# A cross-attention and mixture-of-experts kernel: order of the seam between attention and the shared feed-forward, and the engine that casts its activations

### What does this kernel compute?

```python
q_prime = relu(einsum('bhnd,fd->bhnf', q, Wqf)); k_prime = relu(einsum('bhnd,fd->bhnf', k, Wkf))
kv = einsum('bhnf,bhne->bhfe', k_prime, v); qkv = einsum('bhmf,bhfe->bhme', q_prime, kv)
out = qkv / (qk_sum + 1e-08)                      # then out @ Wo.T + bo
x = x + attention(layernorm(x), ctx, ctx, mask)
xt = layernorm(x).reshape(T, D)
top_p, top_i = top_k(softmax(xt @ gate_w), 2)
for k in range(2):
    pos = cumsum(onehot(top_i[:, k]))[...] - 1    # place in the expert's queue
    h = gelu(buf @ w1 + b1); y = h @ w2 + b2 + gelu(buf @ wd) @ wu
    out = out + y[e, pos] * keep * top_p[:, k]
sh = gelu(xt @ sw1 + sb1) @ sw2 + sb2 + gelu(xt @ swd) @ swu
x = x + out + 0.2 * sh
```

### What was edited?

The last batch's attention product (attend) moves ahead of the first logits on TensorE. The first router round, the output projection of the batch before and the transposes of the last batch's outputs follow one group of the shared feed-forward. The groups of the first chunk then run with only places(0) between them, up to the adapter, before the last batch's outputs are turned back and projected. The shared output's second half for the first chunk, formerly after the last logits, stands around them. The high halves of the shared activations of these two chunks are cast on ScalarE behind each GELU (cast_groups, semaphore h_cast), except those of the adapter; VectorE keeps the subtraction (shared_low_groups). PSUM banks of the seam are assigned by a list, and VectorE's and ScalarE's lists are reordered to match. The experts' and the tail's code is the same except for the count that a semaphore is compared with.

```diff
@@ -89,20 +89,21 @@
         if b < 1:
             qkv, to, tb, wo = [], [], [], []
         if last:
-            order += kf + qkv + qf + kv + to + tkv + tb + t2 + [("lg", 0, 0)] + wo + [("tlg", 0, 0)]
-            order += [("qkv", b, 0), ("qkv", b, 1), ("pos", 0, 0)]
-            drained += kf + qf + to + tkv + tb + t2 + wo + [("tlg", 0, 0), ("pos", 0, 0)]
+            order += kf + qkv + qf + kv + to + tkv + tb + t2 + [("qkv", b, 0), ("qkv", b, 1)]
+            drained += kf + qf + to + tkv + tb + t2
         else:
             tx, k, v, q = ([(stage, b + 1, 0)] for stage in ("tx", "k", "v", "q"))
             order += kf + qkv + qf + kv + tx + to + v + tkv + tb + k + q + t2 + wo
             drained += kf + qf + to + tx + v + tkv + tb + k + q + t2 + wo
-    bank = [n % 8 for n in range(len(order) - 1)] + [5]
-
-    seam = [("to", B - 1, 0), ("to", B - 1, 1), ("tb", B - 1, 0), ("t2", B - 2, 0), ("wo", B - 1, 0), ("lg", 1, 0),
-            ("tlg", 1, 0), ("pos", 1, 0), ("t2", B - 1, 0), ("lg", 2, 0), ("tlg", 2, 0), ("pos", 2, 0)]
-    order += seam
-    drained += [g for g in seam if g[0] != "lg"]
-    bank += [5 + (n + 1) % 3 for n in range(len(seam))]
+    bank = [n % 8 for n in range(len(order))]
+
+    seam = (("lg", 0, 0, 5), ("wo", B - 2, 0, 6), ("tlg", 0, 0, 7), ("to", B - 1, 0, 3), ("to", B - 1, 1, 4), ("pos", 0, 0, 5),
+            ("tb", B - 1, 0, 6), ("t2", B - 2, 0, 7), ("wo", B - 1, 0, 5), ("lg", 1, 0, 7), ("tlg", 1, 0, 6), ("pos", 1, 0, 7),
+            ("t2", B - 1, 0, 5), ("lg", 2, 0, 6), ("tlg", 2, 0, 7), ("pos", 2, 0, 5))
+    order += [g[0:3] for g in seam]
+    bank += [g[3] for g in seam]
+    drained += [("tlg", 0, 0), ("wo", B - 2, 0), ("pos", 0, 0), ("to", B - 1, 0), ("to", B - 1, 1), ("tb", B - 1, 0), ("t2", B - 2, 0),
+                ("wo", B - 1, 0), ("tlg", 1, 0), ("pos", 1, 0), ("t2", B - 1, 0), ("tlg", 2, 0), ("pos", 2, 0)]
     return order, bank, drained
 
 
...
@@ -341,7 +343,7 @@
 
         def wait_bank(eng, bank):
 
-            wait_finished(eng, [ORDER[n] for n in range(LAST_ATT) if BANK[n] == bank][-1])
+            wait_finished(eng, [ORDER[n] for n in range(len(ORDER)) if BANK[n] == bank][-1])
 
         block = stack.enter_context(nc.Block())
...
@@ -764,19 +766,25 @@
                     eng.wait_ge(ad_ld, 16)
                     a.activation(sdn_hi[:, :, :, :], down_copies(), ACT.Copy).then_inc(ad_hi, 1)
                     a.activation(sup[:, :], raw_ad[0:AP3, KD * RANK:AD], ACT.Copy).then_inc(ad_hi, 1)
+            def cast_groups(body, ms):
+
+                for m in ms:
+                    gelu_groups(body, [m], S, shared_bias)
+                    eng.wait_ge(gelu_done, body * NG + m + 1)
+                    a.activation(h_hi[:, m, 0:S], h32[m][:, 0:S], ACT.Copy).then_inc(h_cast, 1)
+
+            a.activation(warm[:, :], bcol[:, 0:1], ACT.Gelu)
+            outputs_copy(B - 1)
+            cast_groups(0, range(1))
             logits_copy(0)
             shared_weights_hi(B - 1)
-
-            a.activation(warm[:, :], bcol[:, 0:1], ACT.Gelu)
-            outputs_copy(B - 1)
-            gelu_groups(0, range(2), S, shared_bias)
+            cast_groups(0, range(1, 7))
             ln2_apply(B - 2)
-            gelu_groups(0, range(2, 3), S, shared_bias)
+            cast_groups(0, range(7, MH))
             turned_hi("tb", o_hi, B - 1)
             normed_hi(B - 2)
-            gelu_groups(0, range(3, 6), S, shared_bias)
+            gelu_groups(0, range(MH, NG), S, shared_bias)
             logits_copy(1)
-            gelu_groups(0, range(6, 8), S, shared_bias)
 
             def expert_hi(e, q):
 
@@ -806,14 +814,15 @@
 
 
             ln2_apply(B - 1)
-            gelu_groups(0, range(8, NG), S, shared_bias)
+            cast_groups(1, range(1))
             normed_hi(B - 1)
-            gelu_groups(1, range(1), S, shared_bias)
+            cast_groups(1, range(1, 2))
             logits_copy(2)
-            gelu_groups(1, range(1, 3), S, shared_bias)
+            cast_groups(1, range(2, 3))
             expert_hi(0, 0)
             expert_hi(0, 1)
-            gelu_groups(1, range(3, NG), S, shared_bias)
+            cast_groups(1, range(3, MH))
+            gelu_groups(1, range(MH, NG), S, shared_bias)
             down_hi(0)
 
             eng.wait_ge(z_ready, 2)
@@ -1137,12 +1146,7 @@
             turn_key_values(b)
             turn_back(b - 1)
             turn_normed(b - 2)
-            logits(0)
-            attention_out(b - 1)
-            turn_logits(0)
             attend(b)
-            places(0)
-
 
             def hidden(body, ms, n, wh, wl, dh, dl, mh, ml):
 
@@ -1188,36 +1192,38 @@
 
 
             eng.wait_ge(w_lo[0], 1)
-            shared_hidden(0, 0, range(2))
+            shared_hidden(0, 0, range(1))
+            logits(0)
+            attention_out(B - 2)
+            turn_logits(0)
             turn_outputs(B - 1)
-            shared_hidden(0, 0, range(2, 4))
+            shared_hidden(0, 0, range(1, 3))
+            places(0)
+            shared_hidden(0, 0, range(3, 4))
+            eng.wait_ge(w_lo[1], 1)
+            shared_hidden(0, 0, range(4, MH))
+            eng.wait_ge(ad_lo, 2)
+            shared_hidden(0, 0, range(MH, NG))
             turn_back(B - 1)
             turn_normed(B - 2)
-            eng.wait_ge(w_lo[1], 1)
-            shared_hidden(0, 0, range(4, 6))
             attention_out(B - 1)
             logits(1)
-            shared_hidden(0, 0, range(6, 7))
-            turn_logits(1)
-            shared_hidden(0, 0, range(7, 8))
-
             for q in range(2, 4):
                 eng.wait_ge(w_lo[q], 1)
             shared_out(0, 0, 0, 0)
-            eng.wait_ge(ad_lo, 2)
-            shared_hidden(0, 0, range(8, NG))
+            turn_logits(1)
+            shared_out(0, 0, 1, 0)
+            shared_hidden(1, 1, range(1))
             places(1)
-            shared_out(0, 0, 1, 0)
+            shared_hidden(1, 1, range(1, 2))
             turn_normed(B - 1)
-            shared_hidden(1, 1, range(1))
+            shared_out(0, 0, 0, 1)
             logits(2)
-            shared_hidden(1, 1, range(1, 2))
+            shared_out(0, 0, 1, 1)
             turn_logits(2)
-            shared_hidden(1, 1, range(2, 3))
-            shared_out(0, 0, 0, 1)
+            shared_hidden(1, 1, range(2, 4))
             places(2)
-            shared_out(0, 0, 1, 1)
-            shared_hidden(1, 1, range(3, NG))
+            shared_hidden(1, 1, range(4, NG))
 
             def rows_in(e, par, seen):
 
...
+                for m in ms:
+                    eng.wait_ge(h_cast, body * MH + m + 1)
+                    low(h_lo[:, m, 0:S], h32[m][:, 0:S], h_hi[:, m, 0:S]).then_inc(h_split, 1)
+
+            def shared_low_adapter(body):
+
+                src = h32[MH]
+                eng.wait_ge(gelu_done, body * NG + NG)
+                v.tensor_copy(a_st[:, 0:S], src[0:AP3, 0:S]).then_inc(h_hi_done, 1)
+                eng.wait_ge(h_hi_done, body + 1)
+                mid = slice(RANK, 2 * RANK)
+                low(a_st[mid, 0:S], src[mid, 0:S], a_st[mid, 0:S]).then_inc(h_split, 1)
 
             def add_shared(c, n, tts):
 
@@ -1565,30 +1583,36 @@
                     tok = res[:, TT * c + tt, :]
                     v.scalar_tensor_tensor(tok, ps[3 + tt][:, 0:D], 0.2, tok, ALU.mult, ALU.add).then_inc(sh_evac, 1)
 
-            split_groups(0, range(1), S)
+            shared_low_groups(0, range(1))
+            choose(0)
+            shared_low_groups(0, range(1, 2))
+            attention_sum(B - 2)
+            slots(0)
             divide(B - 1)
-            split_groups(0, range(1, 2), S)
+            ln2_factors(B - 2)
+            shared_low_groups(0, range(2, 5))
             turned_low("tb", o_lo, o_hi, B - 1)
             normed_low(B - 2)
-            split_groups(0, range(2, 4), S)
+            shared_low_groups(0, range(5, 7))
             attention_sum(B - 1)
-            split_groups(0, range(4, 5), S)
             choose(1)
+            shared_low_groups(0, range(7, MH))
             ln2_factors(B - 1)
-            split_groups(0, range(5, 8), S)
+            shared_low_adapter(0)
             slots(1)
+            shared_low_groups(1, range(1))
             normed_low(B - 1)
-            split_groups(0, range(8, NG), S)
-            split_groups(1, range(1), S)
+            shared_low_groups(1, range(1, 2))
+            add_shared(0, 0, [0])
             choose(2)
-            split_groups(1, range(1, 2), S)
+            shared_low_groups(1, range(2, 3))
             slots(2)
-            add_shared(0, 0, [0])
             add_shared(0, 0, [1])
 
             v.tensor_tensor(z[:, :, :], lg[:, :, :], top[:, :, 0:1].to_broadcast([P, NT, E]), ALU.subtract).then_inc(z_ready, 1)
```

More of the change, by code:

```diff
@@ L258, in build_program @@
         g1_full, gelu_done, h_hi_done, h_split = sem("g1_full"), sem("gelu_done"), sem("h_hi_done"), sem("h_split")
+        h_cast = sem("h_cast")
         sh_full, sh_evac = sem("sh_full"), sem("sh_evac")
```

(11 more changed lines are left out.)

### Where does the old version spend its time?

How to read it: one execution, slowest core, us unless ns; L and a number is a source line. 1 busy time by engine, 2 the same in 40 slices (tenths; PEclk the granted TensorE clock), 3 DMA queues, 4 the chain that set the end, 5 groups by cost and what they waited for, 6 DMA issues and landing times.

```text
span 282.5 us, 6056 instructions
## 1 busy us (share of the span) xinstructions
PE 265.7 (94%) x2094; PEld 255.2 (90%) x2094; DVE 212.0 (75%) x511; ACT 172.9 (61%) x341; POOL 95.4 (34%) x124
## 2 busy tenths in 40 slices
PE   8676899999979989899999999999999999999996
PEld 8565899999849889799999999999999999998895
DVE  2248797998738887989689595968969596854876
ACT  3467886889747545748385865938577584815500
POOL 1038648359055775700004031130503204051200
PEclk9879999999979999999999999999999999999999
DMA  6990079803022222260917438093562906010464
GB/s 213 353 311 2 2 216 300 311 1 100 1 77 74 96 75 71 85 196 2 307 63 227 170 115 291 3 300 112 188 204 76 335 0 193 3 33 0 126 216 149
DMA packets 27094, 39.53 MB, mean 140 GB/s; under 512 B 6671, under 2 KB 20518, under 8 KB 27072
## 3 DMA queue, kind: packets, MB, share of 16 engines
q1 hardware_dynamic: 24592, 34.84, 38.6%
q0 software_dynamic: 1920, 3.86, 4.0%
q10 hardware_dynamic: 560, 0.54, 0.6%
HBM read 29.58 MB, written 10.52 MB: 142 GB/s over the span
## 4 chain that ended last, share of the span: by engine, by line
PE 80%; DVE 9%; ACT 5%; DMA 2%; issue 2%; POOL 2%; ACTq 0%; DVEq 0%; POOLq 0%
PE bank L889 69%; PE bank L912 2%; DVE h_lo L1348 2%; PE bank L1246 2%; DMA raw<-in_attw 2%; PE bank L976 2%; PE bank L1232 2%; PE bank L991 1%; POOL sw_lo L500 1%; PE bank L1285 1%; DVE aw_lo L1348 1%; DVE h_hi L1550 1%; ACT v_hi L651 1%; DVE o L1482 1%; ACT aw_hi L614 1%
## 5 line engine op out<-in xcount | busy, mean ns | idle before, releaser
L583 POOL DMA_INDIRECT ybuf<-yw,to_row x24 | 27.2, 1133 | 73.8 <-ACT yw L832 69.0
L1348 DVE TENSOR_TENSOR ew_lo<-raw,ew_hi 128x1024 fp32r<-128x1024 f32 (+1 forms) x40 | 44.6, 1117 | 0.5
L1348 DVE TENSOR_TENSOR h_lo<-h_all,h_hi 128x320 fp32r<-128x320 f32 (+1 forms) x80 | 41.5, 518 | 2.8
L1550 DVE CAST h_hi<-h_all 128x320 fp32r<-128x320 f32 (+1 forms) x80 | 25.8, 323 | 22.5 <-ACT h_all L718 22.2
L889 PE MATMUL bank<-h_hi,ew_hi 128*128 128x320 f32 x128 | 40.7, 318 | 0.0
L889 PE MATMUL bank<-xe_hi,ew_hi 128*128 128x320 f32 x128 | 39.9, 312 | 0.0
L889 PE MATMUL bank<-xe_hi,ew_lo 128*128 128x320 f32 x128 | 39.6, 309 | 0.0
L889 PE MATMUL bank<-h_lo,ew_hi 128*128 128x320 f32 x128 | 39.6, 309 | 0.0
L889 PE MATMUL bank<-h_hi,ew_lo 128*128 128x320 f32 x128 | 39.6, 309 | 0.0
L889 PE MATMUL bank<-xe_lo,ew_hi 128*128 128x320 f32 x128 | 39.6, 309 | 0.0
L718 ACT ACTIVATE h_all<-bank,bexp 128x320 f32<-128x320 f32 x64 | 31.9, 530 | 9.3 <-PE bank L889 5.4
(11 more groups left out here) (227 smaller groups left out, 752.2 us busy)
## 6 DMA issues: line engine op xcount, KB each, us to landing
raw<-in_wch SPq DMA_DIRECT2D x36, 512.0 KB, 5.4
xbuf<-pre SPq DMA_DIRECT2D x1, 2580.0 KB, 13.2
ybuf<-pre SPq DMA_DIRECT2D x1, 2048.0 KB, 17.9
yk<-ybuf SPq DMA_DIRECT2D x4, 512.0 KB, 6.7
xg<-xbuf SPq DMA_DIRECT2D x8, 224.0 KB, 3.6
raw_ad<-in_adw SPq DMA_DIRECT2D x9, 160.0 KB
raw<-in_attw SPq DMA_DIRECT2D x5, 256.0 KB, 7.5
res<-in_x SPq DMA_DIRECT2D x4, 256.0 KB, 7.8
```

What stands on the lines that cost most here:

```text
L583: g.indirect_dma_start(out=ybuf, out_offset=bass.IndirectOffsetOnAxis(ap=idx, axis=0), in_=yw[par][0:n, j, :], in_offset=None, bounds_chec ...
L1348: return v.tensor_tensor(dst, src, hi, ALU.subtract)
L1550: v.tensor_copy(h_hi[:, m, 0:n], src[:, 0:n]).then_inc(h_hi_done, 1)
```

### What were the times without the change?

| | |
|---|---|
| time, median of 3 runs | 282.46 us (281.78 to 282.52) |
| the profiled execution: its own time, span | 284.27 us, 282.5 us |
| PE (TensorE matmul) | 265.7 us busy, 94% of the span, 2094 instructions |
| PEld (weight loads) | 255.2 us, 90% |
| DVE (VectorE) | 212.0 us, 75% |
| ACT (ScalarE) | 172.9 us, 61% |
| POOL (GpSimd) | 95.4 us, 34% |
| the chain of waits that ended last, by engine | PE 80%, DVE 9%, ACT 5%, DMA 2%, issue 2%, POOL 2% |
| granted TensorE clock, mean of the span | 0.982 of full speed |

### What happened to the run time?

Change in run time: +1.5%.

The changed kernel takes 286.76 us (median of 4, 286.37 to 288.76) beside 282.49 us before on the same chip: a ratio of 1.0146, 95% interval 1.0108 to 1.0184. It is slower, by about 4.3 us. A ratio is taken over the executions and not from the two medians, whose quotient can differ from it by up to 0.25%; one execution over 1.5% above the fastest of its kernel (290.45 us, with the order alone changed) is left out. Run again beside other kernels it took 286.46 us against 283.35 us, a ratio of 1.0120 (1.0064 to 1.0177). No matmul came or went (2094 both times), and ScalarE took over 16 casts.

What follows compares the result with a forecast made beforehand. The routing chain was taken to hold the stage's end: last slots 0.6 us later, minus 0.4 us of slack, plus 0.2 us net, with TensorE's gains of about 2 us becoming a wait for xg: 282.7 us, range 281.2 to 284.0.

Steps and rivals of the forecast that it cites:

- the frame: Seam, 80 to 150 us: TensorE nearly full, no matmul added or removed, reordering frees at most about 4 us; routing holds the end.
- the slot chain: Routing to first expert: last dispatch at 110.86 us after a 2.00 us idle for slot_i; rows arrive about 0.4 us before use.
- the groups' casts: ScalarE, last batch: a cast of about 0.4 us behind the 0.48 us GELU, so it reaches o_hi later.
- the projection 0.9 us later: Last batch's output projection: starts 0.9 us later, with nothing between turn_back and it, and ScalarE reaching o_hi later.
- the sum: Routing chain, from projection through turn_normed and last slots: 0.6 us later at the slots, minus 0.4 us slack, plus 0.2 us net.
- the last turn_normed (the transposes of the last normed rows) 0.4 us later (its slack eats half): After the last batch's projection: the last turn_normed comes 0.4 us later, since its slack eats half the delay.
- last slots 0.6 us later: Routing chain behind the last turn_normed: the last slots come 0.6 us later.
- The slack of 0.4 us: Routed rows before TensorE's transposes at 121.32 us: they arrive about 0.4 us before use, which is subtracted from the delay.
- the 2.1 us: From the rows' transposes to the first expert matmul at 123.45 us: 2.1 us of high and low halves of the rows.
- The faster rival: DVE without the casts gives last slots 1.5 us earlier, transposes follow: about 281.0 us; chance 0.25 of over 0.3% faster.
- The slower rival: ScalarE's queue delays o_hi and the logits copy by another microsecond: about 283.6 us; chance 0.28 for slower.

### Why was the prediction wrong?

The prediction was 282.7 us, no change, within 281.2 to 284.0, with a chance of 0.28 for slower. The measured 286.76 us lies outside.

The main cause of the slower time is that the new order starts the last batch's output projection later, and the first expert hangs on it by a chain that TensorE's saved time can't shorten. Counted from the last transposes that all orders share, the projection starts at 18.8 us instead of 16.9 in the profile of the kernel before (15.8 in an execution of the old order without low clock). From its start to the last slots it was 15.2 to 15.4 us in all nine profiled executions whose clock stayed up in between, old order or new. So the delay of 1.9 to 3.0 us goes nearly whole into the last slots, and from there, less about 0.4 us of slack, into the dispatches, the rows and the first expert: at full clock in the seam the first expert starts 46.6 us from that point in the new order and 44.1 in the old, and the difference is 0.9% of the kernel. With the order alone changed the kernel took 287.26 us (1.0144 of before); with the casts alone moved to ScalarE 282.76 us (1.0011). The second part of the loss is TensorE's clock, and its size is less certain. The waits now lie together, and the mean granted clock was 0.978 in ten executions of the changed kernel against 0.985 in 49 of the kernel before; where a profile shows the low clock behind these waits, it lasts 3 to 7 us. With 33 matmuls put into the waits, whose results nobody reads, the mean clock was 0.988 and the kernel took 285.25 us, still 0.8% over; at equal mean clock (0.980 to 0.982) the changed kernel took 0.8% more too.

Point by point:

- Right: the frame. Matmul work is unchanged, the wait before the first logits (1.64 us) and the one before the last logits went, and TensorE's gains became waits. The stage's end is held by the routing chain: with GpSimd's bias addition to the last two batches cut to one column the wait moved from the adapter's activations (a_st, 2.34 us) to the routed rows (xg, 2.17 us, about 1.7 of it from a low clock earlier in that execution), and the kernel took 287.90 us, no less. In the changed kernel itself the wait is for a_st, whose cast ends with GpSimd's addition, which starts as the last dispatch ends; so it hangs on the same dispatches.
- Right: the slot chain was named as what decides, and the groups' casts were sized rightly (0.42 us measured, 0.4 estimated).
- Wrong, and the step that failed: "the projection 0.9 us later" measured 1.9 us, counted from the transposes of batch 2's outputs (1.66 on the clock of the two profiles). The 0.9 us covers only what lies between turning the last batch's outputs back and projecting them, and that was sized rightly: 3.3 us against 2.4, for ScalarE's GELU and cast of one more group stand ahead of the high half of the outputs (o_hi). What the sum put at nothing, without a reason, is that VectorE's division, and so the turning back itself, comes later: the division ended at 15.5 us against 14.5 in the profile before and 13.4 in one of the old order at full clock. The first logits start at 4.6 us instead of 2.7 (the product and one group now stand ahead of them), VectorE's run of choice, sum, places and division begins later, and one cast in it, of the experts' numbers, took 0.94 us beside GpSimd's 2.38 us low half of the weights, where the kernel before took 0.17.
- Wrong with it: "the last turn_normed (the transposes of the last normed rows) 0.4 us later (its slack eats half)" measured 1.3 us, and "last slots 0.6 us later" 1.7 us (34.1 against 32.4). The slack of 0.4 us behind them was right: the rows are turned 1.4 us later.
- Wrong, missing: what happens once TensorE waits. The sum ended at the rows' arrival and took the 2.1 us from there to the first expert as fixed. It was 3.4 us: the rest of the shared output ran behind the 2.34 us wait, at half clock from 122 to 125 us. In a second profile of the same kernel, at full clock there, it was 2.1 us.
- Wrong: the profile before was taken as typical. Its own time was 284.27 us against a median of 282.46, and its trace showed the clock at 0.57 from 80 to 84 us. Part of what the change removes there was a low clock of that execution: of two more profiles of the old order, the one with the bias addition cut has it too and the one with the casts moved has not.
- The faster rival rested on VectorE, freed of the casts, giving the last slots 1.5 us earlier. VectorE was not short of time at the last slots: it waited for TensorE's logits there, 0.5 us before and 1.94 us after the change, and with the casts alone moved the way from the projection to the slots stayed 15.4 us. The slower rival, ScalarE delaying o_hi by another microsecond for 283.6 us, named the right place but not the larger part, which came from VectorE's list.

Both halves of the order were tried apart. With the last batch's product ahead of the first logits alone, the kernel took 285.69 us (1.0102): the product takes 2.8 us and fills a wait of 1.64, so the projection of batch 2 comes later, VectorE's unbroken run of sum, choice, slots and division starts 1.1 us later than in the old order at full clock, and TensorE waited 3.54 us for its end; in the profiled execution the clock then fell and cost the projection another 1.3 us. With the long run of groups (and the casts) but the product back behind the first logits the kernel took 286.48 us (1.0088): the turning back waited for no division, but no group was left for the 1.4 us in which o_hi and o_lo are made. Both delay the same projection, and their losses don't add up: together 1.2 to 1.5%. How they divide it stays open, since the intervals overlap.

The Trainium skill, TensorE: Matmul & The Clock Gate, section Part 1: The HAM clock gate, says that the array's clock is halved after idling and that how many matmuls run slow varies between runs of one kernel. The traces agree: the same 1.64 us wait was followed by the low clock in the profile before and not in that of the casts alone, and the same 2.3 us wait for a_st in the first profile of the changed kernel but not in its second.

### What carries over to other kernels?

Where a serial chain across engines sets a stage's end, list its links and ask of each moved item whether it now stands ahead of a link on any engine's list; filling a wait on the chain with work that the next link doesn't need yet delays that link by whatever the filler exceeds the wait (2.8 us into 1.64; the next link came 1.1 us later). Keep independent work back for the places where a step needs two other engines in turn, rather than running it all early. Before resting a sum on one profile, compare its own time with the median and look for stretches with a low granted clock.

### What did the runs show of the hardware?

- TensorE's clock fell to the lower level behind waits much shorter than the stretch that then ran slow: 0.38, 0.54 and 1.43 us between 93 and 97 us in the changed kernel with the small bias addition, then 0.50 from 98 to 100 us; with the order alone changed, 0.50 from 96 to 102 us. In neither of the two profiles of the changed kernel did it follow these waits. With fifteen unread matmuls in them the clock stayed at 1.00 there in both profiled executions, and the mean clock of all executions rose from 0.978 to 0.985.
- Some VectorE casts beside a GpSimd instruction took several times as long, and ended as it ended: a cast of 128x8 took 0.94 us instead of 0.17 and ended at 88.04 us, GpSimd's subtraction at 88.01; the cast into a_st took 3.26 us instead of 0.31 and ended at 120.05 us, GpSimd's additions at 119.88. The Trainium skill, SBUF — State Buffer, section Who interferes with whom, describes an exclusive lock on a port pair that the two engines share, held for a whole instruction. The lengths and ends agree with that; by the records the cast had started 0.6 us before GpSimd's addition and still waited for it, though GpSimd's starts are rough.
